# Gated linear attention with experts: scores, chunk states and state products as plain float32 matmuls

**Profile.** How to read it: one execution, slowest core, us unless ns; L and a number is a source line. 1 busy time by engine, 2 the same in 40 slices (tenths; PEclk the granted TensorE clock), 3 DMA queues, 4 the chain that set the end, 5 groups by cost and what they waited for, 6 DMA issues and landing times.

```text
span 2213.9 us, 34454 instructions
## 1 busy us (share of the span) xinstructions
PE 2046.6 (92%) x9824; PEld 1598.1 (72%) x9824; DVE 1882.1 (85%) x3440; ACT 1258.9 (57%) x2603; POOL 1054.9 (48%) x833
## 2 busy tenths in 40 slices
PE   5799999999999999999899999999999999989992
PEld 3677777777777777776677777777777777767772
DVE  5899899888888999868988888888888988837886
ACT  5565555555565555543555655555656565637882
POOL 2354445445454545444355555545555454534661
PEclk9899999999999999999999999999999999999996
DMA  6312121212121212135121212121212121128668
GB/s 250 91 51 56 45 57 47 57 47 57 40 64 35 67 36 67 37 91 176 38 67 39 63 38 62 38 67 38 67 38 67 36 66 32 53 95 273 215 213 318
DMA packets 147549, 182.33 MB, mean 82 GB/s; under 512 B 12936, under 2 KB 89320, under 8 KB 147455
## 3 DMA queue, kind: packets, MB, share of 16 engines
q1 hardware_dynamic: 137310, 155.52, 23.8%
q0 software_dynamic: 8704, 25.21, 3.2%
q10 hardware_dynamic: 1440, 0.58, 0.1%
HBM read 152.90 MB, written 28.37 MB: 82 GB/s over the span
## 4 chain that ended last, share of the span: by engine, by line
PE 83%; DVE 5%; issue 5%; DMA 3%; ACT 2%; POOL 1%; ACTq 0%; SPq 0%; DVEq 0%; POOLq 0%
PE PJ L1248 13%; PE PJ L1249 12%; PE PJ L1250 12%; PE OU L1248 5%; PE OU L1250 5%; PE OU L1249 5%; PE YE L1250 2%; PE YE L1249 2%; PE YE L1248 2%; PE SC L1248 2%; PE YI L1248 2%; PE CS L1248 2%; PE CS L1250 2%; PE CS L1249 2%; PE OU L1344 2%
## 5 line engine op out<-in xcount | busy, mean ns | idle before, releaser
L458 POOL TENSOR_TENSOR zl<-yb,zh 128x512 fp32r<-128x512 f32 x122 | 167.8, 1375 | 216.3 <-ACT zh L976 216.3
L1248 PE MATMUL PJ<-xnh,wqh 128*128 128x512 f32 x544 | 222.6, 409 | 14.2 <-DVE t L1795 14.2
L742 POOL TENSOR_TENSOR gm<-gbc,amask 128x512 f32<-128x512 f32 x128 | 167.3, 1307 | 139.1 <-DVE wfl L1881 90.5
L992 ACT ACTIVATE qh<-t 128x512 fp32r<-128x512 f32 x128 | 80.9, 632 | 252.9 <-DVE t L1798 252.9
L1248 PE MATMUL PJ<-xnh,wgh 128*128 128x512 f32 x512 | 211.4, 413 | 4.2 <-POOL wgl L712 4.2
L1249 PE MATMUL PJ<-xnl,wqh 128*128 128x512 f32 x544 | 214.1, 394 | 0.0
L1250 PE MATMUL PJ<-xnh,wql 128*128 128x512 f32 x544 | 214.0, 393 | 0.0
L1249 PE MATMUL PJ<-xnl,wgh 128*128 128x512 f32 x512 | 206.3, 403 | 0.0
L1250 PE MATMUL PJ<-xnh,wgl 128*128 128x512 f32 x512 | 205.6, 402 | 0.0
L1248 PE MATMUL OU<-woh,zh 128*128 128x512 f32 x488 | 191.4, 392 | 3.8 <-POOL zl L458 3.8
L1250 PE MATMUL OU<-woh,zl 128*128 128x512 f32 x488 | 191.0, 391 | 0.0
(11 more groups left out here) (557 smaller groups left out, 6238.3 us busy)
## 6 DMA issues: line engine op xcount, KB each, us to landing
gbc<-decay_exponents SPq DMA_DIRECT2D x128, 256.0 KB, 4.8
stage<-in_wq SPq DMA_DIRECT2D x72, 256.0 KB, 3.7
stage<-in_wg SPq DMA_DIRECT2D x64, 256.0 KB, 2.6
stage<-in_wo SPq DMA_DIRECT2D x64, 256.0 KB, 2.5
gbc<-in_wm SPq DMA_DIRECT2D x48, 256.0 KB, 3.1
stage<-in_wkv SPq DMA_DIRECT2D x34, 256.0 KB, 2.6
experts<-in_wm SPq DMA_DIRECT2D x16, 512.0 KB, 6.5
experts<-expert_rows SPq DMA_DIRECT2D x16, 512.0 KB, 13.3
```

The costliest lines, as they stand in the source:

```text
L458: nc.gpsimd.tensor_tensor(lo[:], yb[:, c, :], hi[:].bitcast(F32), ALU.subtract).then_inc(S["zlo"], 1)
L742: g.tensor_tensor(gm[:, c % 2, :].rearrange("p (h i) -> p h i", h=HG), gbc[:, c % 2, :].rearrange("p (h i) -> p h i", h=HG), amask[:].unsq ...
L1248: nc.tensor.matmul(out_, a_hi, b_hi, start=first, stop=False)
```

**Timings so far.**

| what | before |
|---|---|
| median of three runs | 2235.84 us (2227.21 to 2246.15) |
| the profiled execution | 2215.74 us, span 2213.9 us |
| TensorE matmul (PE) busy | 2046.6 us, 92% |
| VectorE (DVE) busy | 1882.1 us, 85% |
| ScalarE (ACT) busy | 1258.9 us, 57% |
| GpSimd (POOL) busy | 1054.9 us, 48% |
| mean granted TensorE clock | 0.976 of full speed |

**Task.**

```python
q = _apply_rope(q, cos, sin)
k = _apply_rope(k, cos, sin)
...
xc = chunked(v * dt[..., None])
...
scores = jnp.einsum('bhnid,bhnjd->bhnij', qc, kc)
...
y_intra = jnp.einsum('bhnij,bhnjd->bhnid', scores * decay, xc)
...
k_dec = kc * jnp.exp(Glast - G)[..., None]
cstates = jnp.einsum('bhnjd,bhnje->bhnde', k_dec, xc)
...
def step(state, inp):
    dec, cs = inp
    return (state * dec + cs, state)
...
y_inter = jnp.einsum('bhnid,bhnde->bhnie', qc * jnp.exp(G)[..., None], prev)
y = (y_intra + y_inter).reshape(B, H, L, D).transpose(0, 2, 1, 3)
```

**Change tried.** Scores, chunk states and the products of queries with states are each one float32 matmul on unsplit operands. Keys and queries are turned in place into the buffers that held the high parts, the weighted values and key rows are no longer split, and the running state alternates over three buffers, two of which held its parts. The values, the weighted scores, and all projections stay split.

```diff
+        kf, qf, vwf, knf = t2[:, 0, :], qhf, vwhf, as_f32("knh")
+        states = [st, sthf, stlf]
...
-                    def rope_lo(i, hi, lo):
-                        at.wait("ropehi", i + 1)
-                        g.tensor_tensor(lo, t2[:, (5 * b + i) % 2, :], hi.bitcast(F32),
-                                        ALU.subtract).then_inc(S["ropelo"], 1)
...
-                        def rope_hi(i, hi):
-                            at.wait("rope", i + 1)
-                            a.activation(hi, t2[:, (5 * b + i) % 2, :], ACT.Copy).then_inc(S["ropehi"], 1)
...
-                            mm3(SC[:].rearrange("p (h i) -> p h i", h=HG), kh[:, cs], kl[:, cs], qh[:, :, cs],
-                                ql[:, :, cs], True, True).then_inc(S["score"], 1)
+                            nc.tensor.matmul(SC[:].rearrange("p (h i) -> p h i", h=HG), kf[:, cs], qf[:, :, cs],
+                                             start=True, stop=True).then_inc(S["score"], 1)
...
-                            at.wait("vwlo", c + 1)
+                            at.wait("vw", c + 1)
                             if c == 0:
-                                at.wait("knlo", 1)
+                                at.wait("kn", 1)
...
-                            mm3(CS[:], knh[:, c, :], knl[:, c, :], vwh[:], vwl[:], True, True).then_inc(S["cstate"], 1)
+                            nc.tensor.matmul(CS[:], knf[:, c, :], vwf[:], start=True, stop=True).then_inc(S["cstate"], 1)
...
-                            at.wait("stlo", c)
+                            at.wait("stt", c)
...
-                                ins = mm3(YE[:, hs], sth[:, hs], stl[:, hs], qh[:, h, cs], ql[:, h, cs], True, True)
+                                ins = nc.tensor.matmul(YE[:, hs], states[c - 1][:, hs], qf[:, h, cs], start=True,
+                                                       stop=True)
...
-                        at.wait("ropelo", 4)
-                        at.wait("q3lo", 1)
+                        at.wait("rope", 5)
                         scores(0)
...
-                            v.tensor_tensor(t2[:, slot, :], t1[:], t2[:, slot, :], ALU.add).then_inc(S["rope"], 1)
+                            v.tensor_tensor(turned, t1[:], turned, ALU.add).then_inc(S["rope"], 1)
...
-                        def vw_lo(c):
-                            at.wait("vwhi", c + 1)
-                            for h in range(HG):
-                                hs = slice(h * P, (h + 1) * P)
-                                ins = v.scalar_tensor_tensor(vwl[:, hs], vf[:, c * P:(c + 1) * P], head(2, c, h),
-                                                             vwh[:, hs].bitcast(F32), ALU.mult, ALU.subtract)
-                            ins.then_inc(S["vwlo"], 1)
...
-                        vw_lo(0)
-
-                        at.wait("ropehi", 5)
-                        v.tensor_tensor(ql[:, 3, :], t2[:, (5 * b + 4) % 2, :], qh[:, 3, :].bitcast(F32),
-                                        ALU.subtract).then_inc(S["q3lo"], 1)
-                        at.wait("knhi", 1)
-                        v.tensor_tensor(knl[:], TR[:, 0:3 * P].rearrange("p (a b) -> p a b", a=3),
-                                        knh[:].bitcast(F32), ALU.subtract).then_inc(S["knlo"], 1)
...
-                                        ins = v.scalar_tensor_tensor(st[:, hs], st[:, hs], head(3, c, h),
-                                                                     CS[:, hs], ALU.mult, ALU.add)
+                                        ins = v.scalar_tensor_tensor(states[c][:, hs], states[c - 1][:, hs],
+                                                                     head(3, c, h), CS[:, hs], ALU.mult, ALU.add)
...
-                            if c < 3:
-                                at.wait("sthi", c + 1)
-                                v.tensor_tensor(stl[:], st[:], sth[:].bitcast(F32), ALU.subtract).then_inc(
-                                    S["stlo"], 1)
```

More of the change, by code:

```diff
@@ L297, in build @@
             proj=10, tr=2, score=4, cstate=3, yinter=3, yintra=4, ssq=1, spread=1, oproj=4,
-            vraw=1, ropehi=5, vhi=1, knhi=1, dec=4, expg=3, vwhi=3, whi=4, sthi=3, tanh=4, ysq=4,
+            vraw=1, vhi=1, kn=1, dec=4, expg=3, vw=3, whi=4, tanh=4, ysq=4,
             rsln=1, rms=1, zhi=4,
-            coef=1, roperd=5, rope=5, q3lo=1, knlo=1, wsc=4, wlo=4, vwlo=3, stt=3, stlo=3, yt=3, y=4, gated=4, u=4, z=4, accd=4,
-            ropelo=4, vlo=1, gmask=4, zlo=4,
+            coef=1, roperd=5, rope=5, wsc=4, wlo=4, stt=3, yt=3, y=4, gated=4, u=4, z=4, accd=4,
+            vlo=1, gmask=4, zlo=4,
         )
@@ L762, in step @@
                     if first and half == 0:
-                        pool.wait_ge(to_act, 3)
-                        pool.wait_ge(gtr, 1)
-                        rope_lo(0, kh[:], kl[:])
                         v_lo()
-                        rope_lo(1, qh[:, 0, :], ql[:, 0, :])
                         weight_lo(0)
                         weight_lo(1)
-                        rope_lo(2, qh[:, 1, :], ql[:, 1, :])
                         gmasked(0)
-                        rope_lo(3, qh[:, 2, :], ql[:, 2, :])
                         weight_lo(2)
@@ L779, in step @@
                         gmasked(0)
-                        rope_lo(0, kh[:], kl[:])
                         v_lo()
[L782 to L792, removed]
+                        weight_lo(2)
+                        if not first:
+                            z_lo(pool, at, 0)
+                        weight_lo(3)
+                        gmasked(1)
                     for c in range(NCH - 1):
@@ L1005, in exp_g, with weighted @@
                             a.activation(yb[:, c, :], gbc[:, c % 2, :], ACT.Exp).then_inc(S["expg"], 1)
-                        def vw_hi(c):
+                        def weighted(c):
                             if c:
@@ L1012, in vw_hi @@
                             for h in range(HG):
-                                ins = a.activation(vwh[:, h * P:(h + 1) * P], vf[:, c * P:(c + 1) * P], ACT.Copy,
+                                ins = a.activation(vwf[:, h * P:(h + 1) * P], vf[:, c * P:(c + 1) * P], ACT.Copy,
                                                    scale=head(2, c, h))
-                            ins.then_inc(S["vwhi"], 1)
+                            ins.then_inc(S["vw"], 1)
                         def weight_hi(i):
@@ L1037, in v_hi, with key_rows @@
                             a.activation(vh[:], TR[:], ACT.Copy).then_inc(S["vhi"], 1)
-                        def kn_hi():
+                        def key_rows():
                             at.wait("tr", 2)
-                            a.activation(knh[:], TR[:, 0:3 * P].rearrange("p (a b) -> p a b", a=3),
-                                         ACT.Copy).then_inc(S["knhi"], 1)
+                            a.activation(knf[:], TR[:, 0:3 * P].rearrange("p (a b) -> p a b", a=3),
+                                         ACT.Copy).then_inc(S["kn"], 1)
                         if first and half == 0:
-                            act.wait_ge(cums, 1)
-                            rope_hi(0, kh[:])
                             decays_ends(0)
@@ L1049, in step @@
                             decays_turned(0)
-                            for done in xts_out:
-                                act.wait_ge(done, 32)
-                            rope_hi(1, qh[:, 0, :])
                             decays_exp(1)
@@ L1056, in step @@
                             weight_hi(1)
-                            kn_hi()
-                            rope_hi(2, qh[:, 1, :])
+                            key_rows()
                             decays_log(1)
-                            rope_hi(3, qh[:, 2, :])
                             at.wait("coef", 1)
-                            vw_hi(0)
+                            weighted(0)
                             decay(0)
@@ L1065, in step @@
                             weight_hi(3)
-                            rope_hi(4, qh[:, 3, :])
                             decays_ends(1)
@@ L1084, in step @@
                                     rms_batch(at, half)
-                            rope_hi(0, kh[:])
                             v_hi()
-                            rope_hi(1, qh[:, 0, :])
+                            weight_hi(2)
                             if not first:
                                 z_hi(at, 0)
-                            weight_hi(2)
+                            weight_hi(3)
                             at.wait("coef", 1)
[L1092 to L1095, removed]
+                            weighted(0)
+                            key_rows()
                             decay(0)
-                            rope_hi(3, qh[:, 2, :])
-                            rope_hi(4, qh[:, 3, :])
                             if not first:
@@ L1108, in step @@
                                 if c < 2:
-                                    vw_hi(c + 1)
```

(23 more changed lines are left out.)

**Forecast.** The prediction took TensorE, busy 92% of the span, to bound the kernel. Its terms, -50 (wait ahead of scores) - 5 (small waits) + 49 (wide products) - 23 (heads), gave -29 us, so 2207 us, range 2172 to 2245.

**Outcome.** The kernel now needs 4.2% less time.

The changed kernel takes 2142.04 us (median of 4 runs, 2140.56 to 2143.8) against 2233.31 us for the kernel before (4 runs, 2227.21 to 2246.15): ratio 0.9584, 95% interval 0.954 to 0.9628. That is 91.3 us less, where 29 were forecast.

The account below looks back on a forecast made before the run.

Parts of the forecast that it names:

- the other splitting passes: On VectorE, ScalarE and GpSimd: most ran beside TensorE, so removing them was to give nothing by itself.
- shorter queues: On VectorE: with less work queued, small waits were to shrink by perhaps 5 us more.
- the hole: TensorE's wait ahead of a step's first scores, 54.4 us in sum; some 50 us were to go.
- Wide products: Scores and states, 512 columns: 0.9 us each as float32 against 0.68, 224 times, 49 us more.
- Products of a head: Short 128-column products: 0.26 us a head against 0.32, 384 times, 23 us less.
- All other waits of the chunk loop become shorter: Chunk loop: every other wait was to shrink, so TensorE would stay the limit; no size given.
- faster by over 1%: Outcome for the whole kernel's time: chance 0.54, against 0.31 for within 1% and 0.15 for slower by over 1%.

**Why the prediction was right in its main wait and wrong in its size.**

The forecast was 2207 us, 29 us less (2172 to 2245); measured were 2142 us, 91 less.

- **The main cause, named and sized rightly.** TensorE stood still for 1.75 us in each step ahead of the first scores, until VectorE had made low parts of values and of the last query. The forecast took 50 us of these 54.4; the wait is 0.0 in the kernel after. Five VectorE passes and a wait for them, put back into the changed kernel, brought it to 2227.6 us. The same passes without the wait gave 2180.5 us. So the wait alone is worth 47.1 us by the times, and 31 x 1.67 = 52 us by the undisturbed steps of the two traces. At 47 to 52 of the 91 us it is the main cause.

- **The step that failed: that the other splitting passes give nothing by themselves, and that shorter queues take only 5 us of small waits.** A second cause was overlooked. In the kernel before, VectorE stalls for 1 to 2.5 us at the head of loop turns in the second half, with no slack to hide it, and TensorE waits for it. Behind some of these waits, and behind 4 or 5 of the 31 holes, TensorE's granted clock falls to 1.2 GHz and loses 1.7 us more. With 17 VectorE instructions less a step (3440 less 2896, by 32 steps) the stalls are gone from the changed kernel. With five of them put back in an idle place, quiet steps stay at 54.2 us, but six steps with a loop head take some 4.6 us more each: 28 us in that trace. By the times it is 38.5 us, part of which is a lower clock where the experts begin. Filling the hole of the old kernel with useless matmuls kept the clock up in the first half, worth 6.8 us there in the trace; the kernel took 12.7 us less.

- **What the sum lacked.** With their measured sizes, the terms of the forecast give -54 for the hole, +38 for the wide products, -42 for the heads and +10 for a wait that grew: -48 us. The undisturbed steps agree: they fell from 55.75 to 54.3 us, and 31 x 1.45 = 45. The rest of the 91 us lies outside the undisturbed steps.

- **Where the rest lies.** Two traces of the old kernel took 2213.9 and 2240.0 us, 75.2 and 101.3 more than the changed kernel. In them the 29 ordinary steps exceed those of the changed kernel by 61.3 and 72.9 us: 29 x 1.45 = 42 by their undisturbed length, and 19 and 31 by disturbances. Two more step lengths, where the halves of the batch meet, take 12 us longer in sum in both traces (178.9 and 178.6 us against 166.8). There TensorE waits 21.6 us in the first trace and 14.2 in the changed kernel, among it 3.8 and 1.3 for GpSimd's remainder for the output projection, and the clock is 0.94 and 0.97. The longer trace holds 12 us more behind the last step, where it has a stretch at the lower clock as the experts begin. All four executions of the changed kernel had a mean clock of 0.981 to 0.983, so by an estimate none held such a stretch (25 us at half clock would lower the mean over 2140 us by 0.006). It was absent from one trace of the old kernel too, so no run shows that the change removes it.

- **Wide products: right way, too dear.** Forecast: 0.22 us more each, 49 us. Measured: 0.86 us against 0.69, so 0.17, and 224 x 0.17 = 38 us. With these alone changed, an undisturbed step was 1.15 us longer. The term was 11 us too dear: the estimate of 0.9 us came from products that were run in column strips.

- **Products of a head: right way, half the size.** Forecast: 0.06 us less each, 23 us. Measured: four heads in 0.90 us against 1.34, so 0.11 a head, and 384 x 0.11 = 42 us. The forecast's 1.28 us ended at the listed start of the next product, 0.06 us early. One short matmul starts 0.11 us after another in both kernels, and there are eight in place of twelve. A quarter of the 0.43 us that one of the two instructions of a wide float32 product takes is 0.11 us as well, so what holds a short float32 matmul to this distance, its columns or its weight load, was not separated. The Trainium skill, "TensorE: Matmul & The Clock Gate", section "LDWEIGHTS (loading the stationary operand)", has a weight load last the number of columns over 1.2 GHz, an estimate of 0.107 us for 128 columns; the distance of 0.11 us in the traces agrees with it.

- **"All other waits of the chunk loop become shorter" was false.** With the shorter product of queries with states, TensorE reaches the last chunk's product with the values before VectorE has its operand: this wait rose from 2.8 to 13.0 us. With the product of queries with states alone changed in the old kernel, it rose to 24.9 us, and the kernel gained 22.7 us and not 42.

By these sizes all products together, with the wait that they lengthened, give 42 - 38 - 10 = -6 us, so nothing: the gain came in the main from what VectorE no longer did, through one wait and through its loop heads. The chance of faster by over 1%, 0.54, was too low for a hole that could be seen in every step.

**What to carry to other kernels.**

Look for the one wait that TensorE has in every turn, and follow it to the pass that ends it: removing the work there is worth the wait's length times the number of turns, and can be worth more, as a hole of under two microseconds was at times followed by a fallen clock here. Compare the lengths of single turns, not only the span: a fixed quiet length and a few longer turns tell a cause per turn from disturbances, whose length differs from run to run. A wait that is removed shows the next one, so price each product together with what TensorE then meets.

**What the hardware showed that was not expected.**

- The code of VectorE's loop can cost time apart from its work. All kernels with at least 3056 VectorE instructions had 62 to 67 packets on instruction queue q14 and stalls of 0.8 to 4.2 us at loop heads, in one of the two halves; the kernel with 2896 had 32 packets and no stall. The packets lie where the stalls are: with five idle-time passes added to the changed kernel, q14 carried 31 packets in the 720 us that hold its six stalls, one at each jump back, and none in 680 us of the other half, which runs the same passes at 54.3 us a step. The old kernel's second trace has 30 packets from 1240 to 1860 us, with its six stalls, and none from 290 to 960 us, without. That the stall is a load of code was not tried by itself; the packets and the place, at the jump back, speak for it. The Trainium skill, "Runtime: NRT & Kernel Launch", section "Instruction fetch mechanics", says that a taken branch whose target is no longer held waits for a DMA of it; what the trace shows agrees. Why the first half stalls in some kernels and the second in others stays open, and so whether the length of the loop decides or the place of its code.
- A wait is followed by a lower clock in some steps and not in others. In the old kernel's two traces the clock fell behind 5 and 4 of its 31 holes. In the kernel with the hole put back it fell with all six waits of 2.5 to 3.0 us at loop heads, and these steps took 60.3 to 60.8 us; steps with the hole of 1.6 us alone took 56.0, at the full clock.
- At the start of the experts the same kernel once ran at a clock of 1.00 and once at 0.50 for some 25 us. What decides it was not tried.
